# A decoder layer's second part: four engines in a new order, with new banks and waits

**Profiler page.** The page is one execution under the profiler, slowest core; times in us unless marked ns, Lnnn a source line. Parts: engine busy times, 40 slices in busy tenths (PEclk is TensorE's granted clock), DMA queues, the critical chain, the costliest instruction groups (busy, mean ns, idle before and its releaser), DMA issues.

```text
span 1267.8 us, 24797 instructions
## 1 busy us (share of the span) xinstructions
PE 1209.8 (95%) x9952; PEld 1013.0 (80%) x9952; DVE 847.9 (67%) x1405; ACT 565.0 (45%) x994; POOL 652.8 (51%) x626
## 2 busy tenths in 40 slices
PE   7899999999999999999999999999999999688885
PEld 6688888888888888888888888888888887576664
DVE  6666765666567655766566657665666558799973
ACT  4444444444444444444444444444444444355542
POOL 5855844364436443645464546454555432367764
PEclk9999999999999999999999999999999999899986
DMA  6100110001000010001000100010000002111110
GB/s 229 53 2 1 39 51 1 1 34 38 14 1 34 1 51 1 26 10 50 1 1 34 51 1 1 34 51 1 1 34 1 1 1 72 36 36 53 60 36 34
DMA packets 12930, 37.20 MB, mean 29 GB/s; under 512 B 2784, under 2 KB 3424, under 8 KB 10896
## 3 DMA queue, kind: packets, MB, share of 16 engines
q1 hardware_dynamic: 12816, 35.61, 8.1%
HBM read 31.41 MB, written 4.19 MB: 28 GB/s over the span
## 4 chain that ended last, share of the span: by engine, by line
PE 80%; DVE 11%; issue 4%; POOL 3%; ACT 1%; DMA 0%; DVEq 0%; SPq 0%; POOLq 0%; ACTq 0%
PE ps L335 14%; PE ps L337 14%; PE ps L336 14%; PE ps L369 9%; PE ps L371 8%; PE ps L370 8%; PE ps L383 5%; PE ps L359 2%; PE ps L360 2%; PE ps L346 2%; DVE prob L897 1%; DVE stats L946 1%; PE ps L426 1%; DVE xsum L1008 1%; POOL rstd L1261 1%
## 5 line engine op out<-in xcount | busy, mean ns | idle before, releaser
L1206 POOL TENSOR_TENSOR swapped<-swapped,const 128x512 f32<-128x512 f32 x160 | 207.1, 1295 | 347.9 <-ACT swapped L642 344.1
L642 ACT ACTIVATE swapped<-ps 64x512 f32<-64x512 f32 x320 | 189.8, 593 | 384.0 <-PE ps L337 381.4
L335 PE MATMUL ps<-x_high,w_high 128*128 128x512 f32 x768 | 304.1, 396 | 4.3 <-DVE by_cos L877 2.3
L336 PE MATMUL ps<-x_low,w_high 128*128 128x512 f32 x768 | 300.7, 392 | 0.0
L337 PE MATMUL ps<-x_high,w_low 128*128 128x512 f32 x768 | 300.7, 392 | 0.0
L877 DVE TENSOR_TENSOR by_cos<-ps,const 128x512 f32<-128x512 f32 x160 | 110.7, 692 | 249.8 <-ACT swapped L642 186.0
L369 PE MATMUL ps<-wo_high,o_high 128*128 128x512 f32 x512 | 204.2, 399 | 0.4
L371 PE MATMUL ps<-wo_high,o_low 128*128 128x512 f32 x512 | 199.8, 390 | 0.0
L370 PE MATMUL ps<-wo_low,o_high 128*128 128x512 f32 x512 | 199.6, 390 | 0.0
L1214 POOL TENSOR_TENSOR q_rot<-by_cos,swapped 128x512 f32<-128x512 f32 x128 | 167.8, 1311 | 11.7 <-DVE by_cos L877 2.3
L335 PEld LDWEIGHTS ps<-x_high,w_high 128*128 128x128 f32 x768 | 145.2, 189 | 34.2 <-DVE by_cos L877 2.8
(11 more groups left out here) (107 smaller groups left out, 1756.5 us busy)
## 6 DMA issues: line engine op xcount, KB each, us to landing
stage<-in_wqkv SPq DMA_DIRECT2D x7, 1536.0 KB, 6.6
stage<-in_wo SPq DMA_DIRECT2D x8, 1024.0 KB, 4.9
ctx_t<-in_ctx SPq DMA_DIRECT2D x16, 256.0 KB, 2.8
out<-final SPq DMA_DIRECT2D x16, 256.0 KB, 2.4
resid<-in_x SPq DMA_DIRECT2D x3, 1024.0 KB, 12.7
stage<-in_wqkv SPq DMA_DIRECT2D x1, 1280.0 KB, 8.5
resid<-in_x SPq DMA_DIRECT2D x4, 256.0 KB, 4.2
raw_w<-in_f_w SPq DMA_DIRECT2D x1, 1024.0 KB
```

Source lines behind the costliest of these rows:

```text
L335: mm(acc, w_high[:, k, cols], x_high[:, k, tok], start=(k == 0), stop=False)
L336: mm(acc, w_high[:, k, cols], x_low[:, k, tok], start=False, stop=False)
L642: return nc.scalar.activation(dst, src, ACT.Copy)
L1206: gp.tensor_tensor(part, part, sin.unsqueeze(1).to_broadcast([P, 8, T]), ALU.mult)\
```

**Starting point.**

| what | value |
|---|---|
| median of three runs | 1266.17 us (1265.28 to 1268.17) |
| the profiled execution | 1269.57 us, span 1267.8 us |
| TensorE (PE) busy | 1209.8 us, 95% |
| VectorE (DVE) busy | 847.9 us, 67% |
| GpSimd (POOL) busy | 652.8 us, 51% |
| ScalarE (ACT) busy | 565.0 us, 45% |
| chain that ended last | PE 80%, DVE 11%, issue 4%, POOL 3%, ACT 1% |

**Computes.**

```python
x = _layernorm(x + _L0_attn_ref(x, Wq, Wk, Wv, Wo, bo))
x = _layernorm(x + _L0_xattn_ref(x, ctx_4096, ctx_4096, ...))
x = _layernorm(x + _L0_ffn_ref(x, ...))
...
routing = softmax(xf @ gate_w.T)
out = xf * (routing @ in_channel_scale) @ sign(weight).T * (routing @ out_channel_scale) + bias
```

**Change tried.** On all four engines the lists of the second part and of `finish` are put in a new order, and the cross attention of the first tiles stands between the pieces of the last attention pass. The banks are dealt out anew: queries share two banks with the values, scores with the keys, and the weighted values, the cross product and the turned tile share two. The second norm is applied by ScalarE, with an offset that GpSimd computes. The first norm of tiles 0 to 7 (statistics, power, application) moves into the last two attention passes and their end; GpSimd takes the powers of four tiles at once. The diff, cut:

```diff
-BANK_V, BANK_K, BANK_Q, BANK_XS, BANK_Y, BANK_CROSS = 0, 2, 4, 4, 6, 6
-BANK_ROUTE, BANK_X2, BANK_SIGN, BANK_IN, BANK_LOGIT, BANK_OUT = 0, 0, 1, 2, 3, 6
+BANK_V, BANK_K, BANK_Q, BANK_XS, BANK_Y, BANK_CROSS = 0, 2, 0, 2, 4, 4
+BANK_ROUTE, BANK_X2, BANK_SIGN, BANK_IN, BANK_LOGIT, BANK_OUT = 6, 4, 7, 6, 7, 6
...
-                    pe.wait_ge(v_low_done, ALL)
-                else:
-                    pe.wait_ge(xv_copied, t)
-                if t >= 6:
-                    pe.wait_ge(scaled_done, t - 5)
+                pe.wait_ge(q_copied, t + 1)
...
             def project_k(t):
+                pe.wait_ge(ctx_loaded[t % 2], 16 * (t // 2) + 16)
+                if t == 0:
+                    pe.wait_ge(blocks_loaded, BLOCKS)
                 if t == 0:
                     pe.wait_ge(masked, 2 * ALL)
-                else:
-                    pe.wait_ge(k_copied, t)
-                if t >= 5:
-                    pe.wait_ge(u_done, t - 4)
-                if t >= 4:
-                    pe.wait_ge(r_exp_done, t - 3)
+                if 1 <= t <= 2:
+                    pe.wait_ge(x_shifted, t)
...
             def weigh(t):
-
-
                 pe.wait_ge(x_normed, t + 1)
                 if t == 0:
-                    pe.wait_ge(resid_added, 4 * ALL)
-                else:
+                    pe.wait_ge(pt_low_done, 2 * ALL)
+                if t >= 1:
                     pe.wait_ge(sum2_done, t)
...
             def cross(t):
                 pe.wait_ge(y_copied, t + 1)
                 pe.wait_ge(xv_copied, t + 1)
-                if t >= 2:
-                    pe.wait_ge(out_scale_copied, t - 1)
+                if t == 1:
+                    pe.wait_ge(o_low_done, 4 * ALL)
+                if t >= 1:
+                    pe.wait_ge(x2_copied, t)
                 for k in range(KT):
                     for h in range(2):
                         for b in range(2):
@@ -531,10 +537,8 @@
 
             def turn_x2(t):
                 pe.wait_ge(x2_done, t + 1)
-                if live(t + 3):
-                    pe.wait_ge(xv_copied, t + 4)
-                if t >= 1:
-                    pe.wait_ge(routing_copied, t)
+                if t == 0:
+                    pe.wait_ge(o_low_done, 4 * ALL - 1)
...
             def finish(n):
-                m = n - 1
-                attention_a(m)
+                pe.wait_ge(o_low_done, 4 * ALL - 4)
+                turn_probs(ALL - 1, 0)
+                project_q(0)
+                project_k(0)
+                pe.wait_ge(o_low_done, 4 * ALL - 4)
+                turn_probs(ALL - 1, 1)
                 project_v(0)
-                project_k(0)
-                attention_b(m)
+                score_x(0)
+                pe.wait_ge(resid_added, 4 * ALL - 4)
+                mix(ALL - 1, 0)
+                project_q(1)
+                project_k(1)
+                pe.wait_ge(resid_added, 4 * ALL - 4)
+                mix(ALL - 1, 1)
                 project_v(1)
-                for r in range(3):
-                    out_project(m, r)
-                project_q(0)
-                out_project(m, 3)
-                score_x(0)
+                score_x(1)
+                weigh(0)
+                project_q(2)
+                project_k(2)
+                cross(0)
...
             over_groups(iteration, finish)
-            for s in range(1, STEPS):
-                if live(s) and s > 1:
-                    project_v(s)
-                if live(s):
-                    project_k(s)
+            for s in range(5, TILES + 5):
+                if live(s - 5):
+                    scale_out(s - 5)
                 if live(s - 4):
-                    route(s - 4)
+                    logits(s - 4)
+                if live(s - 1):
+                    score_x(s - 1)
                 if live(s - 2):
                     weigh(s - 2)
                 if live(s):
                     project_q(s)
                 if live(s - 5):
                     sign_product(s - 5)
+                if live(s - 4):
+                    route(s - 4)
                 if live(s - 3):
                     turn_x2(s - 3)
                 if live(s - 4):
                     scale_in(s - 4)
-                    scale_out(s - 4)
-                if live(s - 3):
-                    logits(s - 3)
                 if live(s):
-                    score_x(s)
+                    project_k(s)
                 if live(s - 2):
                     cross(s - 2)
+                if live(s):
+                    project_v(s)
...
             def apply_first(t):
-                act.wait_ge(offset_done[0], t + 1)
-                apply_norm(0, resid[:, t, :], resid[:, t, :], x1_done)
+                act.wait_ge(offset_done[0], t // BATCH + 1)
+                nc.scalar.activation(resid[:, t, :], resid[:, t, :], ACT.Identity, bias=offset_1[:, t:t + 1],
+                                     scale=rstd_1[:, t:t + 1]).then_inc(x1_done, 1)
+
+            def apply_second(t):
+                if t >= 2:
+                    act.wait_ge(x2_turned, t - 1)
+                    act.wait_ge(x2_biased_done, t - 1)
+                act.wait_ge(offset_done[1], t + 1)
+                apply_norm(1, x2[:, t % 2, :], xsum2[:, :], x2_done)
...
+                if last_chunk:
+                    for t in range(PAIRS, 2 * PAIRS):
+                        apply_first(t)
 
             def finish(n):
-                m = n - 1
-                act.wait_ge(small_loaded, SMALL)
-                act.wait_ge(scales_zeroed, 1)
-                copy(scales[:, :, :], scales_raw[:, :, :]).then_inc(scales_high, 1)
-                act.wait_ge(bias_loaded, BIASES)
-                turn_high(m)
+                copy_scales()
+                turn_high(ALL - 1, 0)
+                turn_high(ALL - 1, 1)
                 copy_v(0)
-                mixed_high(m, 0)
-                mixed_high(m, 1)
-                apply_first(1)
-                mixed_high(m, 2)
+                x_exponential(0)
...
             over_groups(iteration, finish)
-
-            for s in range(1, STEPS):
+            for s in range(4, TILES + 7):
+                if live(s - 5):
+                    copy_route(s - 5)
+                if live(s - 4):
+                    copy_x2(s - 4)
+                if live(s - 5):
+                    split_u(s - 5)
+                if 8 <= s < TILES:
+                    apply_first(s)
+                if live(s - 7):
+                    apply_last(s - 7)
+                if live(s - 1):
+                    copy_v(s - 1)
                 if live(s - 4):
                     route_exponential(s - 4)
-                if live(s) and s > 1:
-                    copy_v(s)
-                if live(s - 1):
-                    x_exponential(s - 1)
-                if live(s) and s > 1:
-                    apply_first(s)
-                if live(s - 4):
-                    copy_route(s - 4)
-                if live(s - 6):
-                    apply_last(s - 6)
+                if live(s - 5):
+                    copy_out_scale(s - 5)
                 if live(s - 2):
                     copy_y(s - 2)
                 if live(s - 3):
-                    copy_x2(s - 3)
-                if live(s - 4):
-                    copy_out_scale(s - 4)
-                    split_u(s - 4)
+                    apply_second(s - 3)
+                if live(s - 1):
+                    x_exponential(s - 1)
...
             def first_stats(t):
-                stats_of(0, t, resid[:, t, :])
-                stats_landed(0, t)
-                moments_of(0)
+                dve.wait_ge(resid_added, 4 * (ALL - CHUNKS) + t + 1)
+                v.bn_stats(stats_1[:, t, :], resid[:, t, :]).then_inc(norm_step[0], 1)
...
+            def second_stats(t):
+                dve.wait_ge(sum2_done, t + 1)
+                if t >= 1:
+                    dve.wait_ge(norm_step[1], 2 * t)
+                v.bn_stats(stats[:, 1, :], xsum2[:, :]).then_inc(norm_step[1], 1)
+
+            def second_moments(t):
+                dve.wait_ge(norm_step[1], 2 * t + 1)
+                if t >= 1:
+                    dve.wait_ge(offset_done[1], t)
+                v.bn_aggr(moments[:, 1, :], stats[:, 1, :]).then_inc(norm_step[1], 1)
 
...
-            def apply_second(t):
-                if t >= 2:
-                    dve.wait_ge(x2_turned, t - 1)
-                    dve.wait_ge(x2_biased_done, t - 1)
-                dve.wait_ge(rstd_done[1], t + 1)
-                v.tensor_scalar(x2[:, t % 2, :], xsum2[:, :], moments[:, 1, 0:1], rstd[:, 1:2],
-                                ALU.subtract, ALU.mult).then_inc(x2_done, 1)
-
...
+                if hoisted:
+                    first_norm(c * PAIRS - 2 * PAIRS)
...
+                    if hoisted:
+                        first_norm(c * PAIRS - 2 * PAIRS + j - 1)
...
             def finish(n):
-
-                m = n - 1
-                turn_low(m)
+                first_stats(8)
+                copy_q(0)
```

(293 more changed lines are left out.)

146 lines of the change are left out of this document (81 added, 65 removed).

**After the run.** New time over old: 0.9706, so faster.

The changed kernel takes 1230.03 us (median of four runs, 1226.57 to 1231.62) against 1266.81 us for the kernel before on the same chip: a ratio of 0.9706, 95% interval 0.9682 to 0.973, 36.8 us less. The profiled executions have spans of 1224.8 and 1267.8 us; that of the kernel after was its fastest and that of the kernel before took 1269.57 us, so the gap between the two profiles is wider than that of the medians.

What follows compares the result with a forecast made beforehand. The prediction took VectorE to bound the steady second part, and latencies with VectorE the hand-over. From 1266.2 us it took 12 (steps), 6 (hand-over) and 9 (tail), added 1 (attention): 1240 us, range 1224 to 1256.

Steps and rivals of the forecast that it cites:

- VectorE's load sets the step, so moved work shortens it: Steady second part: about 9.27 of a 9.79 us step are VectorE's; moving the second norm leaves it 8.16 us.
- VectorE falls to 7.5 us a step and TensorE leads at 8.7 us: Later steady steps: seven tiles' first statistics also leave, VectorE needs about 7.5 us, TensorE leads at 8.7 us with waits.
- Steady steps, 12 us: Second part after attention: each step 1.1 us shorter in about 11 steps, a gain of 12 us.
- Hand-over, 6 us: Start of the second part, bound by latencies and VectorE: cross attention of tiles 0 to 3 runs earlier, gaining 6 us.
- Tail, 9 us: Last tile's maximum to its last norm, 46.4 us: shorter tail steps gain perhaps 9 us.
- Hoisted statistics cost attention 1 us: Attention passes: taking in the hoisted first statistics should cost about 1 us.
- The strongest other side, a loop through the shared pair of banks at 10.8 us a step: Steady steps: sum to next cross product through shared banks takes 10.8 us, time 1272 us; slower had chance 0.07.

**Why the prediction was right in direction and range, and where it failed.**

The forecast was 1240 us (1224 to 1256), faster with 0.90; the kernel takes 1230.03 us. The main cause of the measured outcome is the new order of the four lists, with its banks and waits, which the two moves of work (the second norm to ScalarE, the first norms of eight tiles into the last attention passes) need and without which they bring nothing: with both moves put into the old order the kernel took 1271.67 us, 0.18% more than before, a step of 9.81 us although VectorE had 1.1 of 10 us less to do. In the new order without the second norm's move it took 1239.01 us (ratio 0.9757), in the new order without the hoisted first norms 1242.28 us (0.9811), with all 1230.03 us (0.9706). No run has the new order without either move, so the order's share alone is open; if both costs add, it is about 36.8 - 6.5 - 13.3 = 17 us (an estimate, each cost good to about 4 us). Order and banks were changed together and not told apart.

- **VectorE's load sets the step, so moved work shortens it.** This is the step that failed. In the old order a ring of waits as long as VectorE's list stood beside it: sum, statistics, GpSimd's power, three of GpSimd's large operations in its list, last statistics, next sum. In the kernel before GpSimd's last sum ended 0.04 us ahead of the statistics that read it; with the second norm moved, VectorE waited there for 0.8 us and the ring took 9.81 us in the trace. VectorE's 95% looked like a bound and was one of several. With that ring cut (the last norm and its store taken one step later) a further ring through TensorE's list, up to the scores whose maximum VectorE waits for, held the step at 9.32 us with the work left on VectorE and at 9.52 us with it moved, as the chains of both runs show; no run changes that ring alone. In the new order neither is seen: VectorE's list has no gap, and there the load did count, as the second norm put back cost 0.55 us a step.
- **VectorE falls to 7.5 us a step and TensorE leads at 8.7 us.** The step became 8.05 us and VectorE leads, at 9.93 of 10 us. VectorE's routing operation of 16 elements, 0.23 us before, took 1.36 to 1.39 us in seven of the eight steps between 1131 and 1189 us, held while GpSimd ran an addition of 1.29 us. The second norm had been held in a like way in the kernel before (1.17 us in the steps, behind GpSimd's normalisation, 0.55 us in the last ones), so 0.6 of its 1.11 us were waiting, and in the new order another operation waits instead. With the routing operation's input taken from an accumulator bank it took 0.23 us, the step 7.67 us, and the kernel 1225.75 us.
- **Steady steps, 12 us:** 19.1 us in the trace, 1.74 us a step in place of 1.1.
- **Hand-over, 6 us:** 11.0 us. It was sized without the clock and without the hoist. Between 1080 and 1120 us TensorE had been granted 0.79 and was busy 29.9 of 40 us; between 1060 and 1100 us, the hand-over of the kernel after, it is granted 0.96 and busy 35.9 of 40 us. With the first norms of the eight tiles taken out of the attention passes the hand-over ends 12.8 us later. In the old order the hoist only delayed its end, by 2.6 us between two profiles; TensorE's list there still has the first query product behind three output products of the last pass, which may be why it brought nothing (not tested).
- **Tail, 9 us:** 12.9 us. The clock goes with part of it: from 1220 us the kernel before was granted 0.61, and the eight products of the signs started 0.43 us apart for each of the last five tiles; in the kernel after, whose last 35 us were granted 0.88, they start 0.23 us apart until the last tile, where they too start 0.43 us apart.
- **Hoisted statistics cost attention 1 us:** no cost is seen; the last product of the projections starts at 1043.47 us, 1.5 us earlier than before (1044.96). Of the eight hoisted tiles six, not seven, had had their first statistics after 1070 us.
- **The strongest other side, a loop through the shared pair of banks at 10.8 us a step:** it does not bind. In the kernel after VectorE's list has no gap in the step, and the cross product waits for the copied tile for 0.5 us in all from 1070 us on.

That the time came within the range was in part luck. All four terms missed to the same side, by 1 to 7 us each, and the measured time, 10 us under the forecast, lies inside a range of 16 us to either side. The largest term, the steady steps, had a size near that of the moved work, but the old order shows that this work alone is worth nothing there; it counted only once the rings were gone.

**What to carry to other kernels.**

When engines run in order, an engine busy 95% of a steady step need not be what sets it: follow one step from an operation to the same operation of the next step, and look for a second closed chain of the same length before pricing work that is moved away. The same two moves of work were worth nothing in the old order and about 6 and 13 us in the new one, so test a move in both orders. Where an operation on few elements takes over a microsecond, look in the timeline for what the neighbouring engine runs in just that time. When an order is shifted, shift it in the DMA queue's list as well: with the last norm one step later and its store where it was, the kernel took 1304.53 us, 2.9% more than before.

**What the runs showed of the hardware.**

VectorE's scaling operation with an input in SBUF waits for a large GpSimd operation: 0.23 us alone, 1.36 to 1.39 us beside GpSimd's addition of 1.29 us; with the same operation reading an accumulator bank, started 0.01 us behind GpSimd's addition, 0.23 us. The Trainium skill's page "SBUF — State Buffer", section "Who interferes with whom", says that a VectorE instruction in a two-port mode and a GpSimd instruction share a pair of ports, that one waits for the other's whole length, and that VectorE with at most one SBUF input outside those modes does not contend; the durations here agree. The page gives the pair to the one that issues first. Where the starts lie well apart, the trace agrees: VectorE's second norm, started 0.15 us behind GpSimd's normalisation, took 1.17 us in the kernel before; with the last norm taken one step later it started 0.16 us ahead of it and took 0.54 us, and GpSimd's normalisation took 1.28 us in place of 1.04. Where they lie within 0.05 us, recorded starts do not tell the winner: in the kernel after VectorE's scaling is recorded 0.05 us ahead of GpSimd's addition at 1124.02 us and took 0.23 us, and 0.05 us ahead at 1147.59 us and took 1.38 us.

The statistics of VectorE, with one SBUF input, ran beside GpSimd's operations without such a hold: 0.69 us for the statistics of the kernel after at 1145.39 us, under an operation of GpSimd from 1145.22 to 1146.50 us.

TensorE's granted clock was low where it had had little to do: 0.50, the lower of its two levels (1.2 and 2.4 GHz), between 1070 and 1080 us with the first norms not hoisted, where it was busy 4.56 of 10 us and 4.37 in the window ahead, and 1.00 in the kernel after, where it was busy 8.03. One window's busy time does not tell the clock: the kernel before was granted 0.67 between 1100 and 1110 us, busy 8.06 of 10 us, behind two windows at 5.72 and 6.26.
